# Attention in runs of two: paired value matmuls with a third buffer of turned probabilities, in a two-layer fp32 network

## The chip, the cores and the metric

One NeuronCore of a Trainium2 chip runs the whole program. The metric is the device time of one execution in microseconds (us); lower is better. Five engines work side by side, each through its own list of instructions in order: TensorE (PE; its weight loads are shown as PEld), VectorE (DVE), ScalarE (ACT), GpSimd (POOL) and SyncE (SP), which here only issues DMA transfers. They wait for each other on semaphores that the kernel sets by hand.

## The reference, cut to what matters

The network has two layers on 2 x 1024 tokens of width 128, all in fp32. The change touches only the attention of the second layer: 32 query heads share 16 key/value heads of width 64, with ALiBi slopes and a causal mask.

```
qkv    = inputs @ W_qkv                     # q: 32 heads x 64, k and v: 16 heads x 64
scores = einsum('bhqd,bhkd->bhqk', q, k) / sqrt(64)
scores = scores + slopes[h] * (key_pos - query_pos)
attn   = softmax(where(causal, scores, -inf), axis=-1)
out    = einsum('bhqk,bhkd->bhqd', attn, v) # then joined over heads
return out @ W_out
```

## The kernel before, in words

The attention runs over 16 **head groups** `gg`; a group is one key/value head with its two query heads, A and B. Inside a group the loop goes over four **query chunks** `k` of 512 queries each: `k // 2` is the batch, and `c = k % 2` is the half of the sequence. Because of the causal mask an even chunk sees 4 blocks of 128 keys and an odd chunk 8, so `steps = [4, 8, 4, 8]`, 24 steps `s` for a group. I call an even chunk and the odd one after it a **chunk pair**; a group has two. `heads()` writes the first and the last group out and loops over the 14 between them.

TensorE does in one step, in this order:

* **T**, the turn (L1156): the probabilities of key block `s` are transposed, up to four 128x128 blocks for head A into PSUM bank 4 and as many for head B into bank 5. After the diagonal a step has 3, 2, 1 blocks a head, so T has 8, 6, 4 or 2 transposes. T waits until the banks' last content was copied out, and at `s == 0` until all eight tiles of the chunk were scaled.
* **V**, the values (L1169) of the step before: two matmuls, one for each head, each with 64 output rows in its own half of bank 6, over 512, 384, 256 or 128 columns. They read the copies of banks 4 and 5, called `pt[h][s % 2]`.
* **S**, scores (L1130, L1131) of one or two **tiles** of a chunk that is still to come: tile `i` is query block `i // 2` of head `i % 2`; it is 128 to 512 keys wide for an even chunk, and 640 to 1024 for an odd one. Two tiles fit in PSUM (`scores_ps`), so S waits for the tile two before it to be read.
* **P**, one of the eight projections (L1119) that make q and k of the next group, at steps 3 to 6 of odd chunks, and **O**, the output projection (L1177) of the chunk before, at step 0. Both write bank 7.

ScalarE copies bank 4 to `pt[0]` (L543), takes the exponents of the tiles (L519, with row sums), copies the finished bank 6 to `ot` at step 0 (L533), and splits off the high parts of q and k (L510 to L513, `proj_hi`). VectorE copies bank 5 to `pt[1]` (L857), reads the scores and adds the bias (L827, `bias_tile`; the row maximum comes with it), takes reciprocals of row sums (L832), adds O to the accumulator (L847, `add_head`) and makes the low parts (L811 to L814, `proj_lo`). GpSimd multiplies each tile by its reciprocals (L401), and once a group makes the two bias tables of the next group (L391). A tile thus goes S, bias, exponent, reciprocal, scaling, and then T.

Which tiles a step works on is said by `tiles_at`: an odd chunk at steps 0 to 3 makes the eight tiles of the next even chunk, at steps 4 to 7 seven tiles of the next odd chunk, and the eighth comes at step 0 of the even chunk. The exponents of a step's tiles come one step later (`tiles_before`). The order on each engine is written out by hand; nothing is scheduled.

Of the kernel before, what the change touches and what calls it, by code (L numbers as in the profile page):

```python
# [51 lines left out]
def program(nc, a, out, ctx):  # L52
# [78 lines left out]
    pt = [[take(CH) for _ in range(2)] for h in range(2)]  # L131
# [84 lines left out]
    PROJ_STEP = 3  # L216

    def tiles_at(gg, k, s, last):

        if k % 2:
            ahead, ii = (1, (2 * s, 2 * s + 1)) if s < 4 else (2, (2 * s - 8, 2 * s - 7) if s < 7 else (6,))
        else:
            ahead, ii = 1, (7,) if s == 0 else ()
# [74 lines left out]
    def _(sp):  # L300
# [16 lines left out]
        with sp.Fori(0, KV_HEADS - 1) as g:  # L317
            sp.wait_ge(sem("proj_done"), 8 * g + 8)
            sp.dma_start(wq[:, :], w_qkv[:, bass.ds(g * P + P, P)]).then_inc(sem("wqk_loaded"), 16)
            for r in range(2):  # L320
                sp.dma_start(wk[:, r * HEAD:(r + 1) * HEAD], w_qkv[:, bass.ds(g * HEAD + (KCOL + HEAD), HEAD)]).then_inc(sem("wqk_loaded"), 16)
            for b in range(B):

                sp.wait_ge(sem("av_done"), 2 + STEPS * g + 12 * (b + 1))
                sp.dma_start(v_head[b][:, :, :], v_all[:, 8 * b:8 * b + 8, bass.ds(g * HEAD + HEAD, HEAD)]).then_inc(sem(f"v_loaded{b}"), 16)
            sp.wait_ge(sem("wout_done"), 1 + 4 * g + 4)
            sp.dma_start(wo[:, :], w_out[bass.ds(g * P + P, P), :]).then_inc(sem("wo_loaded"), 16)
# [12 lines left out]
    def _(pool):  # L340
# [42 lines left out]
        def bias_tables(gg):  # L383
# [3 lines left out]
            g.tensor_copy(slopes[:, :], slope8[:, bass.ds(gg * 2, 2)]).then_inc(sem("slopes_ready"), 1)  # L387
            pool.wait_ge(sem("slopes_ready"), gg + 1)
# [5 lines left out]
        def scale_group(gg, k):  # L394
            c = k % 2
            for j in range(4):
                for h in range(2):
                    i = 2 * j + h
                    pool.wait_ge(sem("rowinv_ready"), TILES * gg + 8 * k + i + 1)
                    apart()  # L400
                    g.tensor_scalar(probs[c][j][h], probs[c][j][h], rowinv[:, 8 * c + i:8 * c + i + 1], 1.0, ALU.mult, ALU.mult).then_inc(sem("probs_ready"), 1)  # L401

        pool.wait_ge(sem("v_copied_act"), NT)
        pool.wait_ge(sem("v_copied_dve"), NT)
        bias_tables(0)
        scale_group(0, 0)

        def body(gg, first, last):
            for k in range(4):
                if k == 3 and not last:  # L410
                    pool.wait_ge(sem("biased_ready"), TILES * gg + TILES)
                    bias_tables(gg + 1)
                if k < 3:
                    scale_group(gg, k + 1)
                elif not last:
                    scale_group(gg + 1, 0)
# [13 lines left out]
    def _(act):  # L430
# [104 lines left out]
        def body(gg, first, last):  # L535
            for k in range(4):
                c = k % 2
                for s in range(steps[k]):
# [4 lines left out]
                    A(pt[0][s % 2][:, lo:CH], bank[4][:, lo:CH], ACT.Copy).then_inc(sem("ptA_copied"), 1)  # L543
# [5 lines left out]
                    if k % 2 and PROJ_STEP <= s < PROJ_STEP + 4 and not last:  # L549
                        proj_hi(gg + 1, 2 * (k - 1) + s - PROJ_STEP, k // 2)  # L550

        heads(act, body)
        act.wait_ge(sem("av_done"), 2 + STEPS * KV_HEADS)
# [81 lines left out]
    def _(dve):  # L635
# [194 lines left out]
        def row_inverse(T, c, i):  # L830
            dve.wait_ge(sem("probs_exp"), T + 1)
            V.reciprocal(rowinv[:, 8 * c + i:8 * c + i + 1], rowsum[:, 8 * c + i:8 * c + i + 1]).then_inc(sem("rowinv_ready"), 1)  # L832
# [5 lines left out]
        for T in range(FIRST_TILES):  # L838
            bias_tile(0, T // 8, T % 8, T)
            if T >= 2:  # L840
                row_inverse(T - 2, (T - 2) // 8, (T - 2) % 8)

# [6 lines left out]
        def body(gg, first, last):  # L849
            for k in range(4):  # L850
                c = k % 2
                for s in range(steps[k]):
# [4 lines left out]
                    V.tensor_copy(pt[1][s % 2][:, lo:CH], bank[5][:, lo:CH]).then_inc(sem("ptB_copied"), 1)  # L857
                    for ng, nk, i, T in tiles_at(gg, k, s, last):
                        bias_tile(ng, nk, i, T)
                        if i >= 2:  # L860
                            row_inverse(T - 2, nk % 2, i - 2)
                    before = tiles_before(gg, k, s, first, last)
                    if before and before[-1][2] == 7:
                        _, nk, _, T = before[-1]
                        row_inverse(T - 1, nk % 2, 6)
                        row_inverse(T, nk % 2, 7)
                    if s == 0 and not (first and k == 0):
# [3 lines left out]
                    if k % 2 and PROJ_STEP <= s < PROJ_STEP + 4 and not last:  # L871
                        proj_lo(gg + 1, 2 * (k - 1) + s - PROJ_STEP, k // 2)
# [110 lines left out]
    def _(pe):  # L983
# [150 lines left out]
        pe.sem_inc(sem("av_done"), 2)  # L1134
# [24 lines left out]
        def values(E_, k, s, m, v_loads):  # L1159
# [7 lines left out]
            for h in range(2):  # L1167
                pe.wait_ge(sem("ptB_copied" if h else "ptA_copied"), 1 + E_ + 1)
                t = MM(bank[6][h * HEAD:(h + 1) * HEAD, lo:CH], v_head[b][:, s, :], pt[h][s % 2][:, lo:CH], start=(s == 0), stop=(s == steps[k] - 1))  # L1169
# [8 lines left out]

# [182 lines left out]
```

## Time and profile before

| what | us |
|---|---|
| median of 3 runs (1753.41 to 1756.07) | 1753.47 |
| the profiled execution, its own time | 1752.73 |
| its span, first to last instruction | 1750.9 |
| one head group in the loop | 68.19 |
| attention, first T to last O, at 324.3 to 1401.3 of the span | 1077 |

Times in a row are counted from the start of the span. A row of the timeline stands for one instruction, or for several like it in a run (x8); its length then reaches from the first start to the last end. Ends of matmuls are modelled and reach into the next matmul, so what a run of matmuls costs is the time from its start to the start of the next run.

### The profile page before, as it was taken

The numbers are of one execution on the slowest core, as the hardware profiler recorded it, in microseconds if no ns is written. First come the engines' busy times: TensorE is split into PE (matmuls) and PEld (weight loads), VectorE is DVE, ScalarE is ACT, GpSimd is POOL, SyncE is SP. The second block draws the span as 40 slices with busy tenths as digits, with TensorE's granted clock in tenths as the row PEclk, the third lists the DMA queues.
The fourth block names the chain that finished last, engine by engine and source line by source line (L and its number), as shares of the span: only waits on it lengthen the run. The fifth ranks groups of instructions, "written<-read, shape, count | busy, mean of one in ns | idle before, by whom it ended". The sixth has DMA issues, their size and how long they took to land.

```text
span 1750.9 us, 26174 instructions
## 1 busy us (share of the span) xinstructions
PE 1625.1 (93%) x7190; PEld 884.2 (50%) x7190; DVE 1124.6 (64%) x2690; ACT 990.5 (57%) x2063; POOL 432.4 (25%) x632
## 2 busy tenths in 40 slices
PE   5878886899999999999999999999999969999995
PEld 4334332565555555555555555555555535344442
DVE  4644843676677677667767767776776545665545
ACT  2344452566666666666666666666666545554442
POOL 2000000344333333433433443333334200000000
PEclk7989987899999999999999999999999989999997
DMA  2000000000000000000000000000000100000000
GB/s 82 0 1 1 0 13 12 4 7 18 11 6 16 10 6 10 16 6 10 14 9 10 6 16 10 6 16 10 6 10 13 47 1 1 0 0 1 1 0 24
DMA packets 53953, 18.99 MB, mean 11 GB/s; under 512 B 43308, under 2 KB 52888, under 8 KB 53912
## 3 DMA queue, kind: packets, MB, share of 16 engines
q1 hardware_dynamic: 53912, 18.49, 4.0%
q8 instruction: 20, 0.33, 0.1%
q14 instruction: 21, 0.17, 0.0%
HBM read 9.04 MB, written 1.05 MB: 6 GB/s over the span
## 4 chain that ended last, share of the span: by engine, by line
PE 84%; DVE 8%; ACT 4%; issue 1%; SPq 1%; DMA 0%; POOL 0%; DVEq 0%; ACTq 0%; POOLq 0%
PE bank L1169 17%; PE bank L1156 15%; PE scores_ps L1130 10%; PE scores_ps L1131 8%; PE bank L1119 7%; PE scores_ps L1260 4%; PE bank L1177 4%; PE bank L1236 3%; PE bank L1260 3%; PE scores_ps L1113 2%; PE scores_ps L1072 1%; ACT ot L533 1%; SPq L304 1%; PE scores_ps L992 1%; PE scores_ps L1044 1%
## 5 line engine op out<-in xcount | busy, mean ns | idle before, releaser
L401 POOL TENSOR_SCALAR AR<-AR,rowinv 128x640 f32<-128x640 f32 (+7 forms) x512 | 379.9, 746 | 686.6 <-DVE rowinv L832 673.8
L827 DVE CUSTOM_DVE_ANT_0 AR<-scores_ps,AR 128x640 f32<-128x640 f32 (+7 forms) x512 | 382.3, 751 | 174.0 <-PE scores_ps L1131 151.1
L519 ACT ACTIVATE AR<-AR,negmax 128x640 f32<-128x640 f32 (+7 forms) x512 | 391.0, 768 | 6.3 <-DVE negmax L827 6.1
L1156 PEld LDWEIGHTS bank<-consts,AR 128*128 128x128 f32 x2304 | 266.1, 141 | 166.2 <-issue 97.8
L1169 PE MATMUL bank<-AR,v_head 128*64 128x512 f32 (+3 forms) x1536 | 332.4, 511 | 0.0
L1156 PE MATMUL bank<-consts,AR 128*128 128x128 f32 x2304 | 320.0, 275 | 1.5 <-ACT AR L543 1.5
L543 ACT ACTIVATE AR<-bank 128x512 f32<-128x512 f32 (+3 forms) x384 | 187.8, 489 | 222.6 <-PE bank L1156 218.4
L857 DVE COPY AR<-bank 128x512 f32<-128x512 f32 (+3 forms) x384 | 211.8, 552 | 83.1 <-PE bank L1156 76.2
L1130 PE MATMUL scores_ps<-k_hi,qA 128*128 128x512 f32 (+3 forms) x384 | 157.4, 410 | 3.4 <-DVE negmax L827 2.0
L1130 PEld LDWEIGHTS scores_ps<-k_hi,qA 128*128 128x128 f32 x384 | 72.2, 188 | 174.5 <-issue 104.1
L1130 PE MATMUL scores_ps<-k_hi,qB 128*128 128x512 f32 (+3 forms) x384 | 136.9, 356 | 0.0
L1131 PE MATMUL scores_ps<-k_lo,qA 128*128 128x512 f32 (+3 forms) x384 | 129.4, 349 | 0.0
L1131 PE MATMUL scores_ps<-k_lo,qB 128*128 128x512 f32 (+3 forms) x384 | 129.0, 348 | 0.0
L1169 PEld LDWEIGHTS bank<-AR,v_head 128*64 128x64 f32 x1536 | 76.0, 135 | 64.2 <-issue 64.0
L922 DVE TENSOR_TENSOR AR<-AR 128x1024 f32<-128x1024 f32 x32 | 37.7, 1222 | 103.2 <-ACT AR L569 103.0
L519 ACT ACTIVATION_READ_ACCUMULATOR AR<-AR,negmax 128x1 f32 x512 | 97.8, 191 | 0.0
L510 ACT ACTIVATE qA<-bank 64x512 fp32r<-64x512 f32 x64 | 37.9, 591 | 94.1 <-PE bank L1119 94.1
L1260 PE MATMUL scores_ps<-AR 128*128 128x512 f32 x192 | 86.4, 592 | 0.0
L832 DVE RECIPROCAL rowinv<-rowsum 128x1 f32<-128x1 f32 x512 | 77.8, 157 | 8.7 <-ACT AR L519 8.7
L513 ACT ACTIVATE k_hi<-bank 128x512 fp32r<-128x512 f32 x64 | 38.2, 597 | 73.7 <-PE bank L1119 73.7
L1130 PEld LDWEIGHTS scores_ps<-k_hi,qB 128*128 128x128 f32 x384 | 73.0, 190 | 12.6 <-issue 5.3
L811 DVE TENSOR_TENSOR qA<-bank,qA 64x512 fp32r<-64x512 f32 x64 | 43.8, 684 | 53.7 <-ACT qB L511 53.7
(258 smaller groups left out, 2049.5 us busy)
## 6 DMA issues: line engine op xcount, KB each, us to landing
v_head<-AR SPq DMA_DIRECT2D x32, 256.0 KB, 2.9
wq<-in_L_attn_W_qkv SPq DMA_DIRECT2D x16, 64.0 KB, 1.8
wk<-in_L_attn_W_qkv SPq DMA_DIRECT2D x32, 32.0 KB, 1.7
wo<-in_L_attn_W_out SPq DMA_DIRECT2D x16, 64.0 KB, 1.7
out<-AR SPq DMA_DIRECT2D x4, 256.0 KB, 2.9
AR<-in_L_wmod SPq DMA_DIRECT2D x2, 384.0 KB
AR<-in_L_ffn_expert_w SPq DMA_DIRECT2D x1, 768.0 KB
AR<-in_L_ffn_expert_w SPq DMA_DIRECT2D x1, 512.0 KB
```

The costliest lines, as they stand in the source:

```text
L401: g.tensor_scalar(probs[c][j][h], probs[c][j][h], rowinv[:, 8 * c + i:8 * c + i + 1], 1.0, ALU.mult, ALU.mult).then_inc(sem("probs_ready"), 1)
L519: A(probs[c][j][h], biased[i % 2][:, 0:width[c][j]], ACT.Exp, scale=-1.0, bias=negmax[:, 8 * c + i:8 * c + i + 1], accum_out=rowsum[:, 8 * ...
L543: A(pt[0][s % 2][:, lo:CH], bank[4][:, lo:CH], ACT.Copy).then_inc(sem("ptA_copied"), 1)
L827: V.tensor_tensor_reduce(out=biased[i % 2][:, 0:n], in0=sp_[:, 0:n], in1=bias_tab[h][:, S - n:S], scale=-HEAD ** -0.5, scalar=3e38, op0=AL ...
L832: V.reciprocal(rowinv[:, 8 * c + i:8 * c + i + 1], rowsum[:, 8 * c + i:8 * c + i + 1]).then_inc(sem("rowinv_ready"), 1)
L857: V.tensor_copy(pt[1][s % 2][:, lo:CH], bank[5][:, lo:CH]).then_inc(sem("ptB_copied"), 1)
L1119: MM(bank[7], wq[:, :] if i < 2 else wk[:, :], ch(H0, 2 * b + i % 2), start=True, stop=True).then_inc(sem("proj_done"), 1)
L1130: MM(dst, q, k_hi[b][:, o:o + m], start=True, stop=False)
L1131: last = MM(dst, q, k_lo[b][:, o:o + m], start=False, stop=True)
L1156: t = nc.tensor.transpose(bank[4 + h][:, j * P:(j + 1) * P], probs[c][j][h][:, s * P:(s + 1) * P], ident)
L1169: t = MM(bank[6][h * HEAD:(h + 1) * HEAD, lo:CH], v_head[b][:, s, :], pt[h][s % 2][:, lo:CH], start=(s == 0), stop=(s == steps[k] - 1))
L1260: last = MM(bank[bk + j], e2[:, p, fs], hid_m[s - 1][p // 2][:, p % 2, :], start=False, stop=(p == 3))
```

## The change

The third buffer of turned probabilities makes it possible to hold V back: V now runs at even steps only, the steps `s - 2` and `s - 1` one after the other (`values_pair`), and at step 0 the last two steps of the chunk before. The rest follows from that or goes with it:

* O moves from step 0 to step 1, and `add_head` to step 2. On ScalarE the `ot` copy comes between two exponents.
* The tiles of the odd chunk shift by one place: step 6 makes one tile and step 7 two (`TILE_PLAN`).
* The first of four projections of a chunk pair moves to step 3 of the even chunk, the others stand at steps 3, 5 and 6 of the odd one (`PROJ_PLAN`). The low part of the first is made at step 0 of the odd chunk, ahead of the bias tiles.
* Reciprocals are taken for a step's tiles together, one step after their bias.
* GpSimd copies the slopes of the next group ahead of the last chunk's scalings, and makes the bias tables behind the scaling of tile 7, where they stood before too.
* SyncE issues the loads of the next group in another order: v of batch 0, q and k, v of batch 1, output weights.

The number of matmuls, copies, exponents and bias tiles stays; 512 reciprocals become about half as many.

```diff
-    pt = [[take(CH) for _ in range(2)] for h in range(2)]
+    pt = [[take(CH) for _ in range(3)] for h in range(2)]
...
+    TILE_PLAN = {1: [(1, (0, 1)), (1, (2, 3)), (1, (4, 5)), (1, (6, 7)), (2, (0, 1)), (2, (2, 3)), (2, (4,)), (2, (5, 6))],
+                 0: [(1, (7,)), (1, ()), (1, ()), (1, ())]}
+    PROJ_PLAN = {0: {3: 0}, 1: {3: 1, 5: 2, 6: 3}}
...
# GpSimd
+                if k == 2 and not last:
+                    head_slopes(gg + 1)
+                for i in range(8):
+                    scale_tile(ng, nk, i)
+                if k == 2 and not last:
                     pool.wait_ge(sem("biased_ready"), TILES * gg + TILES)
                     bias_tables(gg + 1)
...
# ScalarE
+                    A(pt[0][(step0[k] + s) % 3][:, lo:CH], bank[4][:, lo:CH], ACT.Copy).then_inc(sem("ptA_copied"), 1)
+                    ready = tiles_before(gg, k, s, first, last)
+                    for ng, nk, i, _ in ready[:1]:
+                        exp_tile(ng, nk, i)
                     if s == 0 and not (first and k == 0):
-                        act.wait_ge(sem("av_done"), 2 + E_)
+                        act.wait_ge(sem("av_done"), 3 + E_)
                         out_copy(4 * gg + k - 1)
-                    for ng, nk, i, _ in tiles_before(gg, k, s, first, last):
+                    for ng, nk, i, _ in ready[1:]:
                         exp_tile(ng, nk, i)
...
# VectorE
+                    if c == 1 and s == 0 and not last:
+                        proj_lo(gg + 1, 4 * (k // 2), k // 2)
+                    if s == 2 and not (first and k == 0):
                         if k == 1:
                             dve.wait_ge(sem("acc_added"), 1 + 4 * gg)
                         add_head(4 * gg + k - 1, (k - 1) % 4)
+                    for ng, nk, i, T in tiles_at(gg, k, s, last):
+                        bias_tile(ng, nk, i, T)
+                    before = tiles_before(gg, k, s, first, last)
+                    if before:
+                        _, nk, i, T = before[-1]
+                        row_inverse(T, nk % 2, i, len(before))
...
# TensorE
+        def values_pair(gg, k, s):
+            E_ = STEPS * gg + step0[k] + s
+            if s:
+                values(E_ - 2, k, s - 2, 4 * gg + k, 16 * gg + 16)
+                values(E_ - 1, k, s - 1, 4 * gg + k, 16 * gg + 16)
...
                     turn(gg, k, s)
-                    if s:
-                        values(E_ - 1, k, s - 1, 4 * gg + k, 16 * gg + 16)
+                    if s % 2 == 0 and not (first and k == 0 and s == 0):
+                        values_pair(gg, k, s)
...
-                    if s == 0 and not (first and k == 0):
+                    if s == 1 and not (first and k == 0):
```

Three places in the program show what moves. First TensorE at steps 1 and 2 of an odd chunk, before (a turn is `bank<-consts,AR`, a value matmul `bank<-AR,v_head`, O is `bank<-ot,wo`):

```order
L1156 MATMUL bank<-consts,AR 128x128 x8
L1169 MATMUL bank<-AR,v_head 64x512 x2
L1125 REGISTER_ALU
L1130 MATMUL scores_ps<-k_hi,qA 128x256
L1131 MATMUL scores_ps<-k_lo,qA 128x256
L1125 REGISTER_ALU
L1130 MATMUL scores_ps<-k_hi,qB 128x256
L1131 MATMUL scores_ps<-k_lo,qB 128x256
L1154 REGISTER_ALU
L1156 MATMUL bank<-consts,AR 128x128 x8
L1169 MATMUL bank<-AR,v_head 64x512 x2
```

And of the change, from the scores of step 1 on:

```order
L1157 MATMUL scores_ps<-k_hi,qA 128x256
L1158 MATMUL scores_ps<-k_lo,qA 128x256
L1152 REGISTER_ALU
L1157 MATMUL scores_ps<-k_hi,qB 128x256
L1158 MATMUL scores_ps<-k_lo,qB 128x256
L1201 REGISTER_ALU
L1202 REGISTER_ALU
L1204 MATMUL bank<-ot,wo 128x512
L1181 REGISTER_ALU
L1183 MATMUL bank<-consts,AR 128x128 x8
L1196 MATMUL bank<-AR,v_head 64x512 x4
```

Step 1 lost its value matmuls and got O; step 2 has four value matmuls in a row.

Second, ScalarE from step 0 to step 2 of an even chunk, before (copies out of the turn are `AR<-bank`, exponents write `AR,rowsum`):

```order
L543 ACTIVATE AR<-bank 128x512
L545 REGISTER_ALU
L532 REGISTER_ALU
L533 ACTIVATE ot<-bank 128x512
L518 REGISTER_ALU
L519 ACTIVATE AR,rowsum<-AR,negmax 128x1024
L543 ACTIVATE AR<-bank 128x384
L518 REGISTER_ALU
L519 ACTIVATE AR,rowsum<-AR,negmax 128x1024
L541 REGISTER_ALU
L543 ACTIVATE AR<-bank 128x256
```

And of the change:

```order
L562 ACTIVATE AR<-bank 128x512
L537 REGISTER_ALU
L538 ACTIVATE AR,rowsum<-AR,negmax 128x896
L567 REGISTER_ALU
L551 REGISTER_ALU
L552 ACTIVATE ot<-bank 128x512
L537 REGISTER_ALU
L538 ACTIVATE AR,rowsum<-AR,negmax 128x1024
L560 REGISTER_ALU
L562 ACTIVATE AR<-bank 128x384
L537 REGISTER_ALU
L538 ACTIVATE AR,rowsum<-AR,negmax 128x1024
```

The exponent of the 896-wide tile 5 came in between the copy of step 0 and the `ot` copy, so the copy of step 1 (128x384) has two exponents and the `ot` copy ahead of it instead of one and the `ot` copy.

Third, VectorE from step 0 to step 1 of an odd chunk, before (`ISA` rows are the bias of a tile and the read of its maximum):

```order
L857 COPY AR<-bank 128x512
L827 ISA AR,negmax<-scores_ps,AR 128x128
L827 ISA negmax 128x1
L827 ISA AR,negmax<-scores_ps,AR 128x128
L827 ISA negmax 128x1
L847 TENSOR_TENSOR ACC<-bank,ACC 128x512
L857 COPY AR<-bank 128x512
```

And of the change:

```order
L883 COPY AR<-bank 128x512
L834 TENSOR_TENSOR qA<-bank,qA 64x512
L835 TENSOR_TENSOR qB<-bank,qB 64x512
L850 ISA AR,negmax<-scores_ps,AR 128x128
L850 ISA negmax 128x1
L850 ISA AR,negmax<-scores_ps,AR 128x128
L850 ISA negmax 128x1
L883 COPY AR<-bank 128x512
```

The two low-part subtractions now stand ahead of the first bias tile, and the accumulator's addition went to step 2.

## Rows read from the trace of the kernel before

**Rows 1.** The page, busy time of each engine, share and instructions.

```profile
PE 1625.1 (93%) x7190; PEld 884.2 (50%) x7190; DVE 1124.6 (64%) x2690; ACT 990.5 (57%) x2063; POOL 432.4 (25%) x632
```

**Rows 2.** Windows: one head group; length, busy us by engine, clock, DMA, GB/s.

```profile
402.09:470.28 68.19, 67.82 (x360) 40.22 (x360) 48.59 (x137) 44.72 (x104) 26.09 (x35) 1.00 0.05 12
```

**Rows 3.** Timeline, odd chunk, steps 2 to 4: start, length, engine, line, operation.

```profile
851.62 1.03 PE L1156 MATMUL bank<-consts,AR 128*128 128x128 f32 x8
852.26 0.60 ACT L543 ACTIVATE AR<-bank 128x512 f32<-128x512 f32 x1 [1.21 <-PE bank L1156]
852.59 1.08 PE L1169 MATMUL bank<-AR,v_head 128*64 128x512 f32 x4
853.60 0.50 PE L1130 MATMUL scores_ps<-k_hi,qA 128*128 128x512 f32 x1
854.17 0.39 PE L1130 MATMUL scores_ps<-k_hi,qB 128*128 128x512 f32 x1
854.55 0.69 DVE L827 CUSTOM_DVE_ANT_0 AR<-scores_ps,AR 128x512 f32<-128x512 f32 x1 [1.14 <-PE scores_ps L1131]
854.63 1.02 PE L1119 MATMUL bank<-H,wq 128*128 128x512 f32 x2
855.49 1.04 PE L1156 MATMUL bank<-consts,AR 128*128 128x128 f32 x8
855.69 0.59 ACT L510 ACTIVATE qA<-bank 64x512 fp32r<-64x512 f32 x1 [1.64 <-PE bank L1119]
856.92 0.69 DVE L811 TENSOR_TENSOR qA<-bank,qA 64x512 fp32r<-64x512 f32 x1 [0.92 <-ACT qB L511]
858.34 0.69 DVE L857 COPY AR<-bank 128x512 f32<-128x512 f32 x1
```

**Rows 4.** Timeline of PE, first group, where a turn has no values behind it.

```profile
324.29 1.04 PE L1156 MATMUL bank<-consts,AR 128*128 128x128 f32 x8
325.08 0.47 PE L1130 MATMUL scores_ps<-k_hi,qB 128*128 128x512 f32 x1
325.86 0.40 PE L1131 MATMUL scores_ps<-k_lo,qB 128*128 128x512 f32 x1
```

**Rows 5.** Timeline of PE, end of an even chunk and start of an odd one.

```profile
842.50 0.65 PE L1169 MATMUL bank<-AR,v_head 128*64 128x256 f32 x4
843.09 1.09 PE L1156 MATMUL bank<-consts,AR 128*128 128x128 f32 x8
844.11 0.44 PE L1169 MATMUL bank<-AR,v_head 128*64 128x128 f32 x4
844.48 0.33 PE L1130 MATMUL scores_ps<-k_hi,qA 128*128 128x128 f32 x1
844.87 0.27 PE L1131 MATMUL scores_ps<-k_lo,qB 128*128 128x128 f32 x1
845.32 1.13 PE L1177 MATMUL bank<-ot,wo 128*128 128x512 f32 x2 [0.18 <-ACT ot L533]
846.29 1.04 PE L1156 MATMUL bank<-consts,AR 128*128 128x128 f32 x8
```

**Rows 6.** Timeline of PE, the attention's last values: 256 and 128 columns together.

```profile
1399.71 0.89 PE L1169 MATMUL bank<-AR,v_head 128*64 128x256 f32 x8
```

**Rows 7.** Timeline of all engines, an even chunk from the T of step 0.

```profile
835.64 1.04 ACT L519 ACTIVATE AR<-AR,negmax 128x896 f32<-128x896 f32 x1
835.70 1.04 PE L1156 MATMUL bank<-consts,AR 128*128 128x128 f32 x8
838.45 1.22 DVE L827 CUSTOM_DVE_ANT_0 AR<-scores_ps,AR 128x1024 f32<-128x1024 f32 x1 [0.48 <-PE scores_ps L1131]
839.52 0.49 ACT L543 ACTIVATE AR<-bank 128x384 f32<-128x384 f32 x1 [0.57 <-PE bank L1156]
839.91 1.14 ACT L519 ACTIVATE AR<-AR,negmax 128x1024 f32<-128x1024 f32 x1
839.96 3.33 POOL L401 TENSOR_SCALAR AR<-AR,rowinv 128x896 f32<-128x896 f32 x3 [1.36 <-DVE rowinv L832]
```

More of the change, by code:

```diff
@@ L392, in bias_tables, with scale_tile @@
             last.then_inc(sem("bias_ready"), 1)
[L394 to L401, printed above, removed]
+        def scale_tile(gg, k, i):
+            c, j, h = k % 2, i // 2, i % 2
+            pool.wait_ge(sem("rowinv_ready"), TILES * gg + 8 * k + i + 1)
+            apart()
+            g.tensor_scalar(probs[c][j][h], probs[c][j][h], rowinv[:, 8 * c + i:8 * c + i + 1], 1.0, ALU.mult, ALU.mult).then_inc(sem("probs_ready"), 1)
         pool.wait_ge(sem("v_copied_act"), NT)
         pool.wait_ge(sem("v_copied_dve"), NT)
+        head_slopes(0)
         bias_tables(0)
-        scale_group(0, 0)
+        for i in range(8):
+            scale_tile(0, 0, i)
         def body(gg, first, last):
             for k in range(4):
-                if k == 3 and not last:
+                ng, nk = (gg, k + 1) if k < 3 else (gg + 1, 0)
+                if k == 3 and last:
+                    continue
+                if k == 2 and not last:
+                    head_slopes(gg + 1)
+                for i in range(8):
+                    scale_tile(ng, nk, i)
+                if k == 2 and not last:
                     pool.wait_ge(sem("biased_ready"), TILES * gg + TILES)
                     bias_tables(gg + 1)
[L413 to L416, printed above, removed]
         heads(pool, body)
@@ L841, in _ @@
                 row_inverse(T - 2, (T - 2) // 8, (T - 2) % 8)
+        row_inverse(FIRST_TILES - 1, 1, 6, 2)
         def add_head(m, k):
@@ L856, in body @@
                     dve.wait_ge(sem("av_done"), E_ + 1)
[L857 to L866, printed above, removed]
-                    if s == 0 and not (first and k == 0):
+                    V.tensor_copy(pt[1][(step0[k] + s) % 3][:, lo:CH], bank[5][:, lo:CH]).then_inc(sem("ptB_copied"), 1)
+                    if c == 1 and s == 0 and not last:
+                        proj_lo(gg + 1, 4 * (k // 2), k // 2)
+                    if s == 2 and not (first and k == 0):
                         if k == 1:
@@ L870, in body @@
                         add_head(4 * gg + k - 1, (k - 1) % 4)
-                    if k % 2 and PROJ_STEP <= s < PROJ_STEP + 4 and not last:
-                        proj_lo(gg + 1, 2 * (k - 1) + s - PROJ_STEP, k // 2)
+                    for ng, nk, i, T in tiles_at(gg, k, s, last):
[4 more added lines that the diff above has]
+                        row_inverse(T, nk % 2, i, len(before))
+                    n = proj_at(k, s, last)
+                    if n is not None and c == 1:
+                        proj_lo(gg + 1, n, k // 2)
         heads(dve, body)
@@ L1181, in body @@
                 for s in range(steps[k]):
-                    E_ = STEPS * gg + step0[k] + s
                     turn(gg, k, s)
-                    if s:
-                        values(E_ - 1, k, s - 1, 4 * gg + k, 16 * gg + 16)
-                    elif not (first and k == 0):
-                        values(E_ - 1, (k - 1) % 4, steps[k - 1] - 1, 4 * gg + k - 1, 0)
+                    if s % 2 == 0 and not (first and k == 0 and s == 0):
+                        values_pair(gg, k, s)
                     tiles = tiles_at(gg, k, s, last)
```

70 lines of the change are left out of this document (42 added, 28 removed).

## The prediction, made before the change was run

> **What bounds the kernel now.** I read the page's busy shares first: TensorE has 93% of the span, no other engine more than 64% [rows 1]. Then one head group in the loop: of 68.19 us PE is busy 67.82, at a granted clock of 1.00, which is the 2.4 GHz level; VectorE has 48.59 and ScalarE 44.72 [rows 2]. So the attention is one unbroken row of matmuls, and there is nothing to gain but what is lost between matmuls. Such losses do not show as idle time, since the modelled end of one run reaches into the next. They show when runs are measured from start to start. That is the third view, the timeline of PE [rows 3, 4, 5, 6]. Last I read the other engines' rows around the places where the order changes [rows 3, 7].
>
> **What a lone V costs.** In an odd chunk T, V and S start at 851.62, 852.59 and 853.60, and P at 854.63: 0.97 + 1.01 + 1.03 = 3.01 us [rows 3]. Once, in the first group, the same T is followed by the same S without V: T takes 0.79, S's first three matmuls 325.08 to 325.86, and a fourth 0.23 (two take 854.17 to 854.63 in rows 3): 0.79 + 0.78 + 0.23 = 1.80 [rows 3, 4]. A lone V thus costs 1.21. How much of this is streaming? V over 256 columns takes 842.50 to 843.09 = 0.59, over 128 columns 844.11 to 844.48 = 0.37, over 512 1.01 [rows 3, 5]: 0.21 for each 128 columns and 0.16 fixed. For 512 columns 0.85 is streaming and 0.36 is switching between T, V and S.
>
> **What the second V of a pair costs.** The kernel has one pair already, the last of all: 256 and 128 columns together reach 0.89 from first start to last end, the 256 alone 0.65 [rows 5, 6]. The second adds 0.24, about its 0.21 of streaming, although it had just waited for a copy. So I take the 0.36 as saved wherever a V moves behind another and its T then meets S. Where T meets O or P instead, only parts can be named: the fixed 0.16, the slower first transposes after a V (T takes 1.02 after V, 0.97 after P [rows 3, 5]), and an unknown share of T's way into V. That is between 0.21 and 0.36; I take 0.30, since T's way into V (0.97 against 0.79) lies nearer the upper end.
>
> A chunk pair has 12 V and will have 6 pairs. The six that vanish as lone runs: steps 1, 3, 5, 7 of the odd chunk with S behind, 4 x 0.36 = 1.44; steps 1 and 3 of the even chunk, 2 x 0.30 = 0.60. Sum 2.04 us.
>
> **O one step later.** At the start of an odd chunk S of two 128-wide tiles starts its last matmul at 844.87; these follow each other by about 0.11 (from 844.48 to 844.87 there are three steps, the first longer), so PE could go on at 844.98. O starts at 845.32, released by the copy to `ot` [rows 5]: 0.34 lost in each chunk pair. With O at step 1 a whole T and an S lie between, and in even chunks S and T. The 0.34 goes. The ceiling is 2.04 + 0.34 = 2.38 us of 34.09 for a chunk pair (half of 68.19 [rows 2]).
>
> **What is late next, even chunk.** I lay the rows end to end, with 0 at T of step 0. PE: T 0.97, V pair (256 and 128) 0.16 + 0.64 to 1.77, S of tile 7 1.03 to 2.80, T of step 1 (six transposes at 0.11) to 3.45, O 0.97 (845.32 to 846.29) to 4.42 [rows 3, 5]. T of step 2 wants step 1's copies. ScalarE copies 0.64 after T began (851.62 to 852.26) until 1.24, then the 896-wide exponent 1.04 to 2.28, `ot`, a copy of the same width, 0.60 to 2.88, the 1024-wide exponent 1.14 to 4.02, and only then the copy of step 1, 0.49, to 4.51 [rows 3, 7]. T is about 0.15 late. Head B is worse: the bias of tile 7 starts 0.38 after its scores (854.17 to 854.55) at 3.18, takes 1.22 to 4.40; behind it stands the joint reciprocal, which waits for the second exponent, until about 4.5; then VectorE's copy of step 1, at most 0.69, to about 5.1 [rows 3, 7]. Head B's half of T could begin at 4.8. Together about 0.5 us. If the queues run a little ahead of these records, it is nothing; if ScalarE or VectorE arrive late from the chunk before, it is twice that.
>
> **What is late next, odd chunk.** P now stands 0.86 ahead of the first T. Its high parts start 1.06 after it (854.63 to 855.69) at 0.20 and take 1.23 (to 856.92), until 1.43 [rows 3]. VectorE copies head B from about 1.1 to 1.8, then makes the low parts, 1.42 (856.92 to 858.34), to 3.2, and only then the first bias tile, some 0.3 for 128 columns (512 take 0.69, 1024 take 1.22 [rows 3, 7]), to 3.5. PE: T 0.97, V pair 0.80, S of tiles 0 and 1 0.50, T of step 1 0.87: at 3.14 S wants tile 0 read, and waits until 3.6. Again about 0.5, with nothing and 1.0 as its bounds. In the old order VectorE reached this bias first, and the low parts came later, in steps with more PE work.
>
> Laid out in the same way, the other copies and bias tiles come 0.2 or more ahead of PE, and a stalled PE gives them more. The loads move behind V, P and O that now end earlier than their next use by a chunk; they cost nothing as long as that distance stands; without it, V of the next group would wait for its landing. The halved reciprocals spare an engine that does not bound. The order of slopes and tables on POOL is hidden behind the low parts on VectorE at step 0; without that cover it would be the first bias that waits.
>
> **The sum.** 2.38 - 1.0 = 1.38 us for a chunk pair, times 30 in groups 0 to 14: 41. The last group has no projections, so turns meet there with copies between; I take 1 us for each of its pairs. In the first group the joint reciprocal of tiles 13 and 14 stands ahead of a copy: 1 us lost. Net 42 us from the profiled execution's 1752.73, which lies 0.74 under the runs' median: **1710 us**. Differences under 0.2% (3.5 us) I count as the same.
>
> **Rivals.**
>
> *The waits hide* (1680): if the queues run ahead of these records, all 2.38 remain: 30 x 2.38 + 2 - 1 = 72. For it speaks that both places miss by half a us only, and that every duration was taken at its full record; against it, that in both places three long instructions stand in one queue.
>
> *The waits are twice as long* (1740): 2.38 - 2.0 = 0.38, 30 x 0.38 + 1 = 12. ScalarE and VectorE would then enter the even chunk late, since the odd chunk's last step makes two wide tiles where one was made. Against it: by load neither is near its limit, 44.7 and 48.6 of about 65.4 [rows 2].
>
> *The second V pays for its weights again* (1756, the same): if the loads of the second V could not run beside the matmuls of the first, each of its two passes would show a load of 0.12 (884.2 over 7190 [rows 1]); 6 x 0.25 = 1.5 a pair, and 2.38 - 1.5 - 1.0 = -0.1. The change would then not do what it says. Against it: the pair in rows 6. The Trainium skill (TensorE: Matmul & The Clock Gate, section The mechanism) states the rule behind this rival: a weight load overlaps with matmuls in flight only where it goes to another row group, and both V here use all 128 rows. By that rule the result would be some 1756; the trace so far does not agree with it, by the 0.24 of rows 6.
>
> *GpSimd's scaling becomes the path* (1764, slower): T of the odd chunk's step 0 needs tiles 6 and 7 scaled. The three scalings take 3.33 in a row and began 4.26 after the even chunk's start (835.70 to 839.96), ending at 7.6 [rows 7]. Tile 5's reciprocal now waits for tile 6's exponent, so they begin at about 4.6 and end at 8.0; T's second half comes at about 8.6 by the layout above. The slack is 0.6. From 0.6 + 1.38 = 2.0 us of lateness on the kernel is slower: if tiles 5 and 6 come one bias and one exponent later than laid out, 1.22 + 1.14 = 2.4, T waits 1.8 and the pair loses 0.4: 30 x 0.4 = 12.
>
> **Chances.** Forecast (between 1695 and 1726) 0.57; the waits hide (under 1695) 0.16; waits up to twice as long (1726 to 1749) 0.14; the same, by bare loads or by waits that eat all, 0.05; slower, by GpSimd's chain or the like, 0.08. Faster thus 0.87. The range from 1682 to 1737 holds the forecast, nearly all of the first rival and half of the second.
>
> **What the new profile would show.** Right: V in runs of x8 with about 0.16 less than two lone ones, and a chunk pair of about 32.7; O without a wait; PE waiting at T of step 2 in even chunks for ScalarE's or VectorE's copy, and at S of step 1 in odd chunks for VectorE's bias, about 0.5 each. Wrong: pairs that cost as much as two lone V; waits at other steps; T of an odd chunk's step 0 released by POOL; a granted clock under 1.00 in the attention.

## The result

| kernel | median us (runs) | ratio to before, 95% interval | first T to start of last O | one chunk pair |
|---|---|---|---|---|
| before | 1753.81 (4: 1753.41 to 1756.07) | | 1077.0 | 34.10 |
| after | 1710.57 (4: 1709.54 to 1715.19) | 0.9756 (0.9736 to 0.9776) | 1036.7 | 32.74 |

The forecast was 1710. The times of a chunk pair, here and below, are taken on PE from the first start of each run of matmuls to the first start of the next, in the profiled execution, as means over 20 chunk pairs in the middle of the attention.

| us per pair | T | V | S | P | O | sum |
|---|---|---|---|---|---|---|
| before | 9.14 | 9.55 | 10.03 | 3.48 | 1.89 | 34.10 |
| after | 9.24 | 8.65 | 9.70 | 3.44 | 1.72 | 32.74 |

The page of the changed kernel, and a head group of it (a window from one O to the O four chunks later), which answer to [rows 1, 2]:

```profile
PE 1569.9 (92%) x7190; PEld 894.3 (52%) x7190; DVE 1103.0 (65%) x2472; ACT 990.2 (58%) x2063; POOL 427.7 (25%) x632
458.98:524.45 65.47, 64.41 (x363) 40.95 (x361) 47.23 (x123) 44.68 (x105) 25.77 (x35) 1.00 0.04 11
```

The group is 2.7 us shorter than in [rows 2]; the granted clock in it is still 1.00. PE's gap (length less busy time) has grown from 0.37 to 1.06 us: less is lost inside the row of matmuls, more in open waits. The timeline of PE at steps 2 and 3 of an odd chunk, the place of [rows 3], shows the first:

```profile
861.66 1.04 PE L1183 MATMUL bank<-consts,AR 128*128 128x128 f32 x8
862.63 1.94 PE L1196 MATMUL bank<-AR,v_head 128*64 128x512 f32 x8
864.50 0.45 PE L1157 MATMUL scores_ps<-k_hi,qA 128*128 128x384 f32 x1
865.32 1.04 PE L1183 MATMUL bank<-consts,AR 128*128 128x128 f32 x8
866.11 0.47 PE L1157 MATMUL scores_ps<-k_hi,qA 128*128 128x512 f32 x1
867.12 1.02 PE L1146 MATMUL bank<-H,wq 128*128 128x512 f32 x2
```

The pair of V lasts 862.63 to 864.50 = 1.87, where a lone one took 1.01: the second costs 0.86. T of step 3 then runs straight into S, 0.79 instead of 0.97. The waits of PE in the loop, from 402 to 1330 us (what waits and for what: us in total, times, longest):

```profile
PE bank L1183 <- DVE AR L883: 8.1, 28, 0.3
PE scores_ps L1157 <- DVE negmax L850: 6.8, 28, 0.2
```

In the same stretch of before the list had one regular wait, O for `ot`; it is gone:

```profile
PE bank L1177 <- ACT ot L533: 5.1, 28, 0.2
```

The waits behind the two new lines start earlier than these figures say, since the modelled ends of the matmuls cover part of them. From start to start they are 0.56 and 0.52 us a pair: T of step 2 in even chunks takes 1.09, and 0.53 in the run `single` below, where it does not wait; T of step 1 in odd chunks takes 1.31, and T of step 3, as long and with S behind it too, 0.79. First T of step 2 of an even chunk, all engines:

```profile
851.67 1.22 DVE L850 CUSTOM_DVE_ANT_0 AR<-scores_ps,AR 128x1024 f32<-128x1024 f32 x1 [0.69 <-PE scores_ps L1158]
852.20 0.49 ACT L562 ACTIVATE AR<-bank 128x384 f32<-128x384 f32 x1
852.74 0.43 PE L1183 MATMUL bank<-consts,AR 128*128 128x128 f32 x2
852.82 0.16 DVE L857 RECIPROCAL rowinv<-rowsum 128x2 f32<-128x2 f32 x1
852.90 0.54 DVE L883 COPY AR<-bank 128x384 f32<-128x384 f32 x1
853.19 3.20 POOL L415 TENSOR_SCALAR AR<-AR,rowinv 128x896 f32<-128x896 f32 x3 [1.56 <-DVE rowinv L857]
853.49 0.44 PE L1183 MATMUL bank<-consts,AR 128*128 128x128 f32 x2 [0.32 <-DVE AR L883]
856.65 1.04 PE L1183 MATMUL bank<-consts,AR 128*128 128x128 f32 x8
```

Head A's copy (852.20 to 852.69) arrives as PE gets there; head B's comes behind the bias of tile 7 and holds the second half of T until 853.49. GpSimd's three scalings end at 856.39; the second half of T of the odd chunk, which needs the last of them, comes half of 0.97 after 856.65, at 857.1. Then S of step 1 of the odd chunk:

```profile
855.79 1.02 PE L1146 MATMUL bank<-H,wq 128*128 128x512 f32 x2
856.85 0.59 ACT L529 ACTIVATE qA<-bank 64x512 fp32r<-64x512 f32 x1 [0.69 <-PE bank L1146]
857.73 0.69 DVE L883 COPY AR<-bank 128x512 f32<-128x512 f32 x1 [1.44 <-PE bank L1183]
858.42 0.33 PE L1157 MATMUL scores_ps<-k_hi,qA 128*128 128x128 f32 x1
858.45 0.68 DVE L834 TENSOR_TENSOR qA<-bank,qA 64x512 fp32r<-64x512 f32 x1
858.92 1.06 PE L1183 MATMUL bank<-consts,AR 128*128 128x128 f32 x8
859.15 0.69 DVE L835 TENSOR_TENSOR qB<-bank,qB 64x512 fp32r<-64x512 f32 x1
859.87 0.29 DVE L850 CUSTOM_DVE_ANT_0 AR<-scores_ps,AR 128x128 f32<-128x128 f32 x1
860.22 0.39 PE L1157 MATMUL scores_ps<-k_hi,qA 128*128 128x256 f32 x1 [0.24 <-DVE negmax L850]
860.80 1.02 PE L1204 MATMUL bank<-ot,wo 128*128 128x512 f32 x2
```

Copy and low parts stand in one row on VectorE from 857.73 to 859.84, and S waits for the small bias tile behind them. S of step 0 passes to T of step 1 in 0.50 (858.42 to 858.92), and O at step 1 runs without a wait.

### The profile page after: what moved, and what is told of

Read it like the earlier page. It is cut to its first block, busy times and chain, and to the rows that moved or that the text cites. A ratio compares the mean times of both kernels' runs of the same rounds, so it can differ in the third digit from the quotient of the medians.

```text
span 1709.2 us, 26173 instructions
## 1 busy us (share of the span) xinstructions
PE 1569.9 (92%) x7190; PEld 894.3 (52%) x7190; DVE 1103.0 (65%) x2472; ACT 990.2 (58%) x2063; POOL 427.7 (25%) x632
## 4 chain that ended last, share of the span: by engine, by line
PE 77%; DVE 11%; ACT 5%; issue 4%; SPq 1%; DVEq 0%; DMA 0%; POOL 0%; ACTq 0%; POOLq 0%
PE bank L1196 16%; PE bank L1183 12%; PE scores_ps L1157 10%; PE scores_ps L1158 8%; PE bank L1146 7%; PE scores_ps L1295 4%; PE bank L1271 3%; PE bank L1295 3%; PE scores_ps L1140 2%; ACT AR L538 2%; PE bank L1204 2%; DVE AR L850 2%; PE scores_ps L1099 1%; SPq L305 1%; PE scores_ps L1019 1%
## 5 line engine op out<-in xcount | busy, mean ns | idle before, releaser
L415 POOL TENSOR_SCALAR AR<-AR,rowinv 128x640 f32<-128x640 f32 (+7 forms) x512 | 375.5, 745 | 654.8 <-DVE rowinv L857 654.7
L850 DVE CUSTOM_DVE_ANT_0 AR<-scores_ps,AR 128x640 f32<-128x640 f32 (+7 forms) x512 | 371.6, 755 | 146.2 <-PE scores_ps L1158 135.9
L1183 PE MATMUL bank<-consts,AR 128*128 128x128 f32 x2304 | 326.8, 276 | 12.2 <-DVE AR L883 9.4
L1196 PE MATMUL bank<-AR,v_head 128*64 128x512 f32 (+3 forms) x1536 | 290.1, 498 | 0.0
L1157 PE MATMUL scores_ps<-k_hi,qA 128*128 128x512 f32 (+3 forms) x384 | 153.2, 399 | 10.0 <-DVE negmax L850 8.5
L1196 PEld LDWEIGHTS bank<-AR,v_head 128*64 128x64 f32 x1536 | 93.2, 136 | 114.5 <-issue 95.3
L1157 PE MATMUL scores_ps<-k_hi,qB 128*128 128x512 f32 (+3 forms) x384 | 142.4, 371 | 0.5 <-DVE negmax L850 0.3
L1146 PE MATMUL bank<-H,wk 128*128 128x512 f32 x128 | 69.6, 626 | 8.2 <-DVE qB L835 5.4
L1158 PEld LDWEIGHTS scores_ps<-k_lo,qB 128*128 128x128 f32 x384 | 73.5, 191 | 6.6
L1158 PEld LDWEIGHTS scores_ps<-k_lo,qA 128*128 128x128 f32 x384 | 73.3, 191 | 5.8
```

What stands on the lines that cost most here:

```text
L850: V.tensor_tensor_reduce(out=biased[i % 2][:, 0:n], in0=sp_[:, 0:n], in1=bias_tab[h][:, S - n:S], scale=-HEAD ** -0.5, scalar=3e38, op0=AL ...
L1146: MM(bank[7], wq[:, :] if i < 2 else wk[:, :], ch(H0, 2 * b + i % 2), start=True, stop=True).then_inc(sem("proj_done"), 1)
L1157: MM(dst, q, k_hi[b][:, o:o + m], start=True, stop=False)
L1158: last = MM(dst, q, k_lo[b][:, o:o + m], start=False, stop=True)
L1183: t = nc.tensor.transpose(bank[4 + h][:, j * P:(j + 1) * P], probs[c][j][h][:, s * P:(s + 1) * P], ident)
```

## The experiments

All are edits of the changed kernel. Ratios are to before, run on the same chip.

| run | edit | median us | ratio, 95% interval | pair us |
|---|---|---|---|---|
| single | V one at a time again | 1745.81 | 0.9959 (0.9944 to 0.9973) | 33.95 |
| two_buf | two buffers instead of three | 1764.34 | 1.0057 (1.0039 to 1.0075) | 34.43 |
| low_after | low parts behind the bias tiles | 1725.85 | 0.9849 (0.9836 to 0.9861) | 33.32 |
| copy_first | bias of tile 7 behind the copy | 1726.09 | 0.9846 (0.9833 to 0.9859) | 33.11 |
| both | the two before together | 1741.80 | 0.9931 (0.9919 to 0.9944) | 33.69 |
| low_o2 | low_after, O a step later in odd chunks | 1736.72 | 0.9908 (0.9894 to 0.9921) | 33.55 |
| copy_exp | copy_first, exponent of tile 7 later too | 1714.49 | 0.9782 (0.9768 to 0.9795) | 32.86 |
| best | low_o2 and copy_exp | 1745.63 | 0.9948 (0.9935 to 0.9962) | 33.77 |
| old_tiles | two tiles at step 6, one at 7 | 1723.17 | 0.9839 (0.9824 to 0.9854) | 33.05 |
| split_low | half of the low parts behind the bias | 1707.44 | 0.9747 (0.9733 to 0.9760) | 32.62 |
| even_order | even chunk's queues in another order | 1701.98 | 0.9725 (0.9709 to 0.9741) | 32.39 |
| even_split | even_order and split_low | 1701.86 | 0.9706 (0.9693 to 0.9719) | 32.37 |

### What the pairing and the third buffer are worth

**single** takes the pairing back and leaves all the rest.

```diff
-                    if s % 2 == 0 and not (first and k == 0 and s == 0):
-                        values_pair(gg, k, s)
+                    if s:
+                        values(STEPS * gg + step0[k] + s - 1, k, s - 1, 4 * gg + k, 16 * gg + 16)
...
```

> The changed kernel with the pairing alone undone: each V runs in its own step again, all else (third buffer, O at step 1, projections, tiles, reciprocals) stays. Theory (a lone V costs 0.36 or 0.30 more than the second of a pair): 2.0 us return in each chunk pair, of which the waits of about 1.1 us that the faster PE met can swallow up to that much, so 32.7 becomes 33.6 to 34.7 and the time 1738, at most 1770. Rival (the gain came from the moved O and the projections, pairing is worth nothing): 1711.

35 us of the 43 come back, as expected. A pair takes 1.20 us longer, T of step 2 takes 0.53, and PE has no open wait left in the list; the two of the changed kernel were 1.08 a pair. V in between gives the other engines the time. One wait is there all the same, covered by the modelled ends: T of step 1 in the odd chunk begins 0.24 later behind S than in the changed kernel, for ScalarE's copy behind the high parts of the first projection.

```profile
843.04 0.86 PEld L1183 LDWEIGHTS bank<-consts,AR 128*128 128x128 f32 x8 [0.21 <-ACT AR L562]
```

The pairing thus saves 1.20 + 1.08 - 0.24 = 2.04 us gross, and waits take 0.84 of it. That it is worth nothing falls. No run undoes the move of O, the order of the projections, the joint reciprocals or the order of the loads by itself; what O's move gives is read from the rows of the change alone.

**two_buf** keeps the pairs with two buffers. Each copy then waits for the V two steps back.

```diff
-    pt = [[take(CH) for _ in range(3)] for h in range(2)]
+    pt = [[take(CH) for _ in range(2)] for h in range(2)]
...
-                    act.wait_ge(sem("av_done"), E_ + 1)
+                    act.wait_ge(sem("av_done"), E_ + 2)
...
```

> The changed kernel with two buffers of turned probabilities, not three: the copy of an even step then waits until the first V of that step's pair is done. Theory (the third buffer keeps ScalarE and VectorE from standing still behind their copies): the copy of an even step starts about 1.0 us later, which odd chunks hide behind the rest of V and S, but VectorE's bias tiles behind it come later too; 0.5 to 1 us more in each chunk pair, 1725 to 1740. Rival (the pairs need no third buffer): 1711.

The direction held, the size not: a pair takes 1.69 longer, not 0.5 to 1. Without the third buffer the change is slower than before by 0.6%, and the buffer is worth some 53 us here. The waits of PE, same stretch:

```profile
PE scores_ps L1157 <- DVE negmax L850: 20.4, 27, 0.8
PE bank L1204 <- ACT ot L552: 10.9, 27, 0.4
PE bank L1183 <- ACT AR L562: 5.7, 27, 0.2
PE bank L1146 <- DVE ACC L873: 5.3, 26, 0.2
```

None of them stands behind step 1 of the odd chunk: from step 2 to step 7 the runs of PE last as in the changed kernel, or up to 0.04 less. ScalarE's copies of the even steps come 0.25 to 1.45 us later there, counted from their T, but that is hidden. About 1.1 of the 1.69 is lost at steps 1 to 3 of the even chunk and 0.6 at the start of the odd one, where the queues were late already.

### Moving one instruction at a time

**low_after** moves the low parts of the first projection behind the two bias tiles.

```diff
-                    if c == 1 and s == 0 and not last:
-                        proj_lo(gg + 1, 4 * (k // 2), k // 2)
...
                     for ng, nk, i, T in tiles_at(gg, k, s, last):
                         bias_tile(ng, nk, i, T)
+                    if c == 1 and s == 0 and not last:
+                        proj_lo(gg + 1, 4 * (k // 2), k // 2)
```

> VectorE makes the low parts of the first projection behind the two bias tiles of step 0 of the odd chunk, not ahead of them. Theory (S of step 1 waits 0.5 us for that bias alone): 0.5 x 30 = 15 us less than the changed kernel, about 1695, and no wait at S of step 1. Rival (VectorE is late as a whole, the wait only goes to T of step 2, whose copy now stands behind the low parts): within 4 us of 1711.

The wait of S went, as expected (T with its wait 1.31 to 0.82). But O, which writes bank 7, now waited 0.96 for the low parts that still read it, and the time is above what either side expected; the rival had the wait move, but to T of step 2:

```profile
PE bank L1203 <- DVE qB L835: 22.3, 27, 0.8
```

**copy_first** puts VectorE's copy of step 1 ahead of the bias of tile 7.

```diff
+                    for ng, nk, i, T in (tiles_at(gg, k, s, last) if c else tiles_at(gg, k, 0, last) if s == 1 else []):
+                        bias_tile(ng, nk, i, T)
...
```

> In even chunks VectorE takes the bias of tile 7 behind the copy of step 1 (it stood ahead of it), and the reciprocal of tile 7 behind the copy of step 2. Theory (T of step 2 waits 0.56 us for head B's copy alone): 0.5 us less in each chunk pair, less 0.1 to 0.2 because tile 7 reaches T of the odd chunk later by way of GpSimd's scaling, so about 0.35 x 30 = 10 us less, 1700. Rival (GpSimd's chain has no slack): the whole gain goes to a wait of the odd chunk's first T on the scaling, 1708 to 1715.

T of step 2 gained 0.28 (1.09 to 0.81). With the bias, the exponent of tile 7 came later, and behind it ScalarE's copy of step 2, for which T of step 3 waited 0.65 more, where neither side had looked:

```profile
PE bank L1183 <- ACT AR L562: 16.8, 29, 0.6
```

**both** makes the two edits together.

> The two edits of VectorE's order together. Theory (two separate waits of 0.5 us each): the gains add, 1685. Rival (one late engine, the waits move on): no better than the better of the two alone.

The losses add, 15 and 16 us to 31. No better than one alone, as the rival said, since the waits move on; but its one late engine would not let the losses add. The two places are independent, and each edit moved the wait to the next instruction in a queue.

**low_o2** builds on low_after and gives the late low parts the time that O lacked: O at step 2 of odd chunks, and its addition on VectorE at the end of that step.

```diff
-                    if s == 1 and not (first and k == 0):
+                    if s == 1 + k % 2 and not (first and k == 0):
...
```

> As low_after (low parts behind the two bias tiles of step 0), and in odd chunks O moves on to step 2, its addition on VectorE to the end of step 2. In low_after S no longer waited for the bias (T and S of step 1 as without a wait), but O then waited 0.96 us for bank 7, which the low parts still read. Theory (the bias wait is real, and O's wait for bank 7 is the one that took its place): both waits are gone, 0.5 us less in each chunk pair than in the changed kernel, 1695. Rival (VectorE is late as a whole): a third wait appears at step 2 or 3, and the time stays at 1711 or above.

S and O wait no more; T of step 2 does, 2.29 instead of 0.97, for VectorE's copy of step 1 behind the low parts:

```profile
PE bank L1184 <- DVE AR L883: 38.9, 55, 1.1
```

About half of the 55 are the old waits at T of step 2 in even chunks, which stay (1.09); the new ones are the longer.

So it is VectorE's queue as a whole that is late there, as the rival said.

**copy_exp** builds on copy_first and moves the exponent of tile 7 behind ScalarE's copy of step 2, so that no copy waits for it.

```diff
-                    ready = tiles_before(gg, k, s, first, last)
+                    ready = tiles_before(gg, k, s, first, last) if c or s == 0 else tiles_at(gg, k, 0, last) if s == 2 else []
...
```

> As copy_first (bias of tile 7 behind VectorE's copy of step 1), and on ScalarE the exponent of tile 7 behind the copy of step 2, ahead of which it stood. In copy_first T of step 2 lost its wait, but T of step 3 waited 0.65 us for ScalarE's copy of step 2, which stood behind the now later exponent. Theory: without that exponent ahead of it, 0.56 us are gained at T of step 2, 0.1 to 0.2 lost at the odd chunk's first T (tile 7 is scaled later): about 1700. Rival (tile 7's way through ScalarE, VectorE and GpSimd has no slack at all): the odd chunk's first T waits 0.5 us for the scaling, 1708 to 1715.

T of step 2 gains 0.28, T of the odd chunk's step 0 loses 0.39: the rival. The rows tell more than the time (VectorE, then ScalarE, GpSimd, PE):

```profile
850.98 0.17 DVE L857 RECIPROCAL rowinv<-rowsum 128x2 f32<-128x2 f32 x1 [1.42 <-ACT AR L538]
851.63 1.21 DVE L850 CUSTOM_DVE_ANT_0 AR<-scores_ps,AR 128x1024 f32<-128x1024 f32 x1
852.89 1.15 ACT L538 ACTIVATE AR<-AR,negmax 128x1024 f32<-128x1024 f32 x1 [0.71 <-DVE negmax L850]
854.53 1.12 POOL L415 TENSOR_SCALAR AR<-AR,rowinv 128x1024 f32<-128x1024 f32 x1 [1.07 <-DVE rowinv L857]
855.71 0.66 PE L1183 MATMUL bank<-consts,AR 128*128 128x128 f32 x4 [0.18 <-POOL AR L415]
```

VectorE stood 1.42 us before the joint reciprocal, waiting for tile 6's exponent. The copy and the bias of tile 7 stood behind it, then the exponent, and GpSimd idled 1.07 before it could scale tile 7.

**best** joins low_o2 and copy_exp.

> Both mended edits together. Theory (two waits, each with one successor that is now out of the way): the gains add, 1685. Rival: 1695 to 1711.

It adds their losses and a little more, 35 us against 26 and 4; the theory missed by 60 us, and the time lies above the rival too.

**old_tiles** undoes one part of the change, the shift of the tiles at steps 6 and 7.

```diff
-    ... (2, (4,)), (2, (5, 6))],
+    ... (2, (4, 5)), (2, (6,))],
```

> The changed kernel with the tiles of the odd chunk's last steps as they were: two at step 6, one at step 7, so one exponent less at the start of the even chunk. Theory (the wait at T of step 2 of the even chunk hangs on the bias of tile 7, which follows the scores of tile 7 on TensorE, and not on the exponents): the wait of T stays (1.09 for T of step 1 with its wait), and the time too, 1707 to 1715 us. Rival (the exponents at the chunk's start are the path): T of step 1 goes to about 0.6, gain 0.5 a pair, about 1695 us. Should two wide tiles beside P at step 6 make VectorE late, the time is above 1717.

The wait at T of step 2 goes (1.09 to 0.55), against the theory, and yet some 13 us are lost, as the last sentence of the expectation had it. Two earlier waits take its place. T of step 0 takes 1.27 instead of 0.97: VectorE's copy, behind two wide bias tiles and a low part, ends 0.12 before the second half of T goes on (that row names no releaser). O is 0.48 late, for `ot` behind the exponent of tile 6:

```profile
851.23 0.28 DVE L883 COPY AR<-bank 128x128 f32<-128x128 f32 x1
851.63 0.42 PEld L1183 LDWEIGHTS bank<-consts,AR 128*128 128x128 f32 x4 [0.32 <-issue]
854.37 0.58 ACT L552 ACTIVATE ot<-bank 128x512 f32<-128x512 f32 x1
855.19 1.10 PE L1204 MATMUL bank<-ot,wo 128*128 128x512 f32 x2 [0.31 <-ACT ot L552]
```

The shift is worth 0.31 us a pair: with it, what waits are left come later and are shorter.

### Moving a whole queue

**split_low** leaves the first of the two subtractions ahead of the bias tiles and puts the second behind them.

```diff
...
-                        proj_lo(gg + 1, 4 * (k // 2), k // 2)
+                        proj_lo(gg + 1, 4 * (k // 2), k // 2, 0)
...
+                    if c == 1 and s == 0 and not last:
+                        proj_lo(gg + 1, 4 * (k // 2), k // 2, 1)
```

> The changed kernel with the low parts of the chunk pair's first projection taken apart: the first subtraction stays ahead of the two bias tiles of the odd chunk's step 0, the second goes behind them. Theory (the queue of VectorE from step 0 to step 2 of the odd chunk is the path, and half of the low parts fits on either side): the bias of tile 0 then ends 0.70 us earlier, before S of step 1 wants its place, so T with its wait goes from 1.31 to about 0.85; the second subtraction ends about 0.15 after O could start, so O waits 0.1 to 0.2; the copy of step 1 comes in time for T of step 2. Gain 0.3 to 0.4 a pair, 1698 to 1702 us. Rival (the queue has no slack at all, so each 0.7 that is pushed back is waited for in full): O waits 0.5 or T of step 2 does, no gain, 1708 to 1714. As far as bank 7's readers go, all of the low parts behind the bias tiles cost 0.96 at O; half of that, 0.5, would also give the rival's time.

T with its wait went to 0.82, but S and O together take 0.36 more, most of it the wait of O for the second subtraction. 0.12 a pair is left, which the times can't tell from nothing (0.9747 against 0.9756, intervals over each other). The rival is nearer.

**even_order** changes ScalarE's and VectorE's order in the whole even chunk at once. The exponents, and the reciprocals behind them, come one at each of the steps 0, 1 and 2, behind the step's copy; the bias of tile 7 comes behind the copy of step 1.

```diff
+    def exps_at(gg, k, s, first, last):
+        start = tiles_before(gg, k, 0, first, last)
+        return [start[:1], start[1:], tiles_at(gg, k, 0, last), []][s]
...
-                    ready = tiles_before(gg, k, s, first, last)
+                    ready = tiles_before(gg, k, s, first, last) if c else exps_at(gg, k, s, first, last)
...
-                    for ng, nk, i, T in tiles_at(gg, k, s, last):
+                    for ng, nk, i, T in (tiles_at(gg, k, s, last) if c else tiles_at(gg, k, 0, last) if s == 1 else []):
                         bias_tile(ng, nk, i, T)
-                    before = tiles_before(gg, k, s, first, last)
+                    before = tiles_before(gg, k, s, first, last) if c else exps_at(gg, k, s, first, last)
```

> The changed kernel with the even chunk's queues put in another order as a whole: on ScalarE the copy of step 1 ahead of the second exponent (tile 6), the exponent of tile 7 behind the copy of step 2; on VectorE the reciprocal of tile 5 at step 0, the copy of step 1 ahead of the bias of tile 7, the reciprocal of tile 6 behind that bias, the reciprocal of tile 7 at the end of step 2. Theory (in the run where only tile 7 moved, VectorE stood 1.4 us before the joint reciprocal, waiting for tile 6's exponent, and so tile 7 was late for GpSimd): T of step 2 no longer waits (T of step 1 with its wait 1.09 to about 0.6), tile 7 is scaled about 0.9 us earlier than in that run, and T of the odd chunk's step 0 does not wait either. Gain 0.4 to 0.5 a pair, 1695 to 1699 us. Rival (the even chunk's queues are full as they are, so the wait moves once more, to T of step 3 or to T of the odd chunk's step 0): 1708 to 1716 us.

Its timeline, an even chunk from the copies of step 1 on:

```profile
843.99 0.49 ACT L566 ACTIVATE AR<-bank 128x384 f32<-128x384 f32 x1 [0.59 <-PE bank L1187]
844.32 0.56 DVE L887 COPY AR<-bank 128x384 f32<-128x384 f32 x1 [1.03 <-PE bank L1187]
844.38 1.14 ACT L542 ACTIVATE AR<-AR,negmax 128x1024 f32<-128x1024 f32 x1
844.79 1.21 DVE L854 CUSTOM_DVE_ANT_0 AR<-scores_ps,AR 128x1024 f32<-128x1024 f32 x1
844.98 0.60 PE L1187 MATMUL bank<-consts,AR 128*128 128x128 f32 x4
846.05 1.15 ACT L542 ACTIVATE AR<-AR,negmax 128x1024 f32<-128x1024 f32 x1 [0.17 <-DVE negmax L854]
847.69 1.12 POOL L419 TENSOR_SCALAR AR<-AR,rowinv 128x1024 f32<-128x1024 f32 x1 [0.28 <-DVE rowinv L861]
848.86 0.42 PEld L1187 LDWEIGHTS bank<-consts,AR 128*128 128x128 f32 x4 [0.20 <-POOL AR L419]
```

T of step 2 runs without a break (0.53; 1.09 after the change). T of the odd chunk's step 0 still waits 0.18 for tile 7, where the theory saw no wait, so the gain is 0.35 a pair, not 0.4 to 0.5; the attention is 10.2 us shorter (1026.5 against 1036.7). The profiled run took 1698 us; the other runs of this kernel lie between 1700 and 1708, against an expected 1695 to 1699. The mechanism was right at T of step 2, the size a little high. By the ratios alone the gain over the change is not clear: the two intervals just overlap (up to 0.9741, and from 0.9736).

**even_split** adds split_low to it.

> Both of the two edits before at once: low parts split around the bias tiles, and the even chunk's queues in the other order. Theory (the two places are far enough apart): the gains add, 0.7 to 0.9 a pair, 1683 to 1690 us. Rival (they share VectorE and GpSimd across the chunk border, and the odd chunk starts later or earlier than its own queue is ready for): the gains do not add, 1695 us or more.

The pair is as long as without the split (32.37), so the gains do not add, as the rival said: what T saves, 0.48, S and O lose again (S of step 1 0.95 instead of 0.58, O 0.96 instead of 0.86), with O waiting for the second subtraction. Its ratio, 0.9706 (0.9693 to 0.9719), lies under that of the change, 0.9756 (0.9736 to 0.9776), with no overlap: this version beats both kernels, and by the pair's times it is the even chunk's order that does it.

## Why the prediction was right

Its sum per pair was 2.38 less 1.0 = 1.38; the trace shows 1.35. Point by point:

* **The second V, 0.85**: measured 0.86 for 512 columns. A step with S behind saves 0.35 (forecast 0.36), one with O or P behind 0.30 (0.30). This settles the rival that the second V pays for its weights. The prediction priced that rival too low: a V stands in the rows as four matmuls (x4) with a load each, so four loads of 0.12 would have cost 0.5 and not 0.25, which makes the miss the clearer. The Trainium skill (TensorE: Matmul & The Clock Gate, section The mechanism) says a load is pulled ahead of matmuls in flight if its row group does not conflict "or the background weight buffer" is its target. The prediction weighed only the sentence on row groups. The V here share all rows, so by the measured 0.86 that sentence does not hold here, and the wider rule can: the loads of the second V add nothing to its streaming. Which buffer they went to no row shows.
* **O, 0.34**: the S ahead of O went from 0.84 to 0.50. Right.
* **The wait in the even chunk, 0.5**: measured 0.56, at T of step 2, on VectorE's copy, as said. Three details were wrong. ScalarE's copy is not 0.15 late, it comes just in time. And the reciprocal ahead of VectorE's copy waits for nothing there: the exponent ahead of ScalarE's copy was over when that copy began, at 852.20, and the bias of tile 7 ends at 852.89. It is the bias that holds VectorE's copy. And O took 0.86 where the layout had 0.97.
* **The wait in the odd chunk, 0.5**: measured 0.52, at S of step 1, on the bias behind the low parts. Right.
* **Not foreseen**: O itself takes 0.86 and 0.86 instead of 0.93 and 0.96, 0.17 a pair less. The waits were 0.08 longer than forecast, S of step 5 takes 0.07 more, and smaller terms the rest. That the sum came out to 0.03 owes something to these.
* **Outside the loop**: 29 pairs from the second O to the 60th took 988.6 and take 949.7, -39.0. From the first T to the second O it took 36.58 and takes 36.55, though a T of 0.65 more now stands ahead of that O: the first pair gained about 0.7, so it lost 0.7 of the loop's 1.35 (forecast 1.0). From the 60th O to the last it took 51.8 and takes 50.4, with that T no longer in it: the last two pairs gained 0.7 (forecast 2). The rest, ahead of and behind the attention, is 1.4 shorter, which is within what these parts vary: in the profiles of the changed kernel and its edits, which share them, the first T comes 320.4 to 325.1 us after the start. The ends of the attention thus gave 1.0 less than forecast, the loop 1.0 less, and that 1.4 outside made up for most of it: that the total came out to 1 us is in part luck.
* **GpSimd's chain** was no bound in the change, with a slack of about 0.7 by the rows (856.39 against 857.1; put at 0.6). In copy_exp it was used up, and 0.39 more.

The rivals that the waits hide (1680) and that they are twice as long (1740) both fell by these rows. The reason given for the waits, long instructions in one queue, bears up: five edits that moved one of them (low_after, copy_first, low_o2, copy_exp, old_tiles) moved the wait with it.

## What to carry to other kernels

When an engine is busy all the time, look for what is lost at the borders between kinds of matmuls, from start to start, and price a run of two by a run of two that the trace already holds. Count the new waits by laying the queues of the other engines end to end; a saving of 2.4 us was halved by them. Where a wait stands behind a full queue, moving one instruction only moves the wait; put the queue as a whole in the order in which its results are needed (in the even chunk here: copies first, then one exponent at a step, for 0.35 us a pair), and check the next engine in the chain for slack before.

## What the runs showed of the hardware

* O (a row of x2 over 512 columns) costs 0.86 us from start to start where it runs on straight from S or T, and 0.96 where it had to wait first (low_after, split_low). It costs 0.96 as well right behind a V, without a wait (single, step 1 of even chunks). What the 0.10 is spent on no run shows.
* Between 128-wide and 64-wide matmuls something is lost: about 0.35 us around a lone V beyond its streaming, which a pair loses once instead of twice. The Trainium skill (TensorEngine Tiling (Array Packing), section Key Properties) says that a change of tiling mode drains the engine; the rows agree with it, as T straight into S takes 0.79 where T into V takes 0.97. They do not show that this is the whole cause: T of six transposes takes 0.60 into S, 0.65 into O and 0.75 into V (single), so O, as wide as S, costs more than S too.
